# Retention sums computed transposed in column tiles of the attention sums' bank

**Profile.** How to read it: one execution, slowest core, us unless ns; L and a number is a source line. 1 busy time by engine, 2 the same in 40 slices (tenths; PEclk the granted TensorE clock), 3 DMA queues, 4 the chain that set the end, 5 groups by cost and what they waited for, 6 DMA issues and landing times.

```text
span 2629.7 us, 40769 instructions
## 1 busy us (share of the span) xinstructions
PE 2305.9 (88%) x12608; PEld 1378.9 (52%) x12608; DVE 1840.2 (70%) x3716; ACT 936.3 (36%) x1409; POOL 823.0 (31%) x788
## 2 busy tenths in 40 slices
PE   4889899897979889797988989798898989998876
PEld 2756555554545555454555545455554545555332
DVE  5746587686858768685876868587686858777333
ACT  1023333333434344333433433343343434343431
POOL 1212234242423423242432324243232424324112
PEclk8565799998989999999999989899998989999989
DMA  6020302213040221304021130402213040211111
GB/s 195 1 62 1 111 17 80 57 57 84 21 117 20 82 59 54 83 21 119 17 91 49 54 83 21 119 17 89 51 54 83 21 119 17 88 47 59 33 33 32
DMA packets 94337, 158.89 MB, mean 60 GB/s; under 512 B 9248, under 2 KB 38816, under 8 KB 89888
## 3 DMA queue, kind: packets, MB, share of 16 engines
q1 hardware_dynamic: 75680, 122.38, 15.9%
q10 hardware_dynamic: 18432, 33.56, 4.3%
HBM read 83.30 MB, written 39.06 MB: 47 GB/s over the span
## 4 chain that ended last, share of the span: by engine, by line
PE 49%; issue 26%; DVE 14%; POOL 6%; ACT 2%; DMA 2%; SPq 1%; DVEq 1%; POOLq 0%; ACTq 0%
PE psum L438 47%; POOL hid L1365 3%; DVE hid L997 2%; DVE rsc L838 2%; PE psum L444 2%; POOL gn L1339 1%; DVE mx L905 1%; DVE xn L780 1%; DVE hn L785 1%; DVE hid L1003 1%; DVE rot L794 1%; DMA d_w<-rows_T 1%; POOL rs L1356 1%; POOL U L1328 1%; DVE gn L863 0%
## 5 line engine op out<-in xcount | busy, mean ns | idle before, releaser
L1175 ACT ACTIVATE arena<-psum 128x1024 f32<-128x1024 f32 x512 | 524.5, 1024 | 950.6 <-PE psum L438 950.6
L1365 POOL TENSOR_TENSOR hid<-hid,wbc 128x512 f32<-128x512 f32 x256 | 340.6, 1330 | 1415.5 <-DVE hid L1003 1415.5
L905 DVE TENSOR_REDUCE mx<-psum 128x2 f32<-128x1024 f32 x512 | 624.3, 1219 | 212.9 <-PE psum L438 210.7
L438 PE MATMUL psum<-qr,krm 32*128 32x128 f32 x2048 | 304.4, 292 | 20.2 <-DVE U L852 20.2
L438 PEld LDWEIGHTS psum<-aqx,akx 26*128 26x128 f32 x1024 | 97.5, 187 | 419.6 <-issue 355.1
L438 PEld LDWEIGHTS psum<-vr,rsc 128*128 128x128 f32 x2048 | 288.0, 207 | 52.4 <-DVE rsc L838 26.6
L438 PE MATMUL psum<-hid,w_down 128*128 128x512 f32 x576 | 310.6, 625 | 1.3 <-POOL hid L1365 1.3
L438 PEld LDWEIGHTS psum<-qr,krm 32*128 32x128 f32 x2048 | 282.7, 202 | 54.3 <-DVE U L852 45.1
L997 DVE SCALAR_TENSOR_TENSOR hid<-hid,psum 128x512 f32<-128x512 f32 x288 | 196.6, 683 | 131.0 <-ACT hid L1222 131.0
L438 PE MATMUL psum<-arena,vt 128*9 128x512 f32 x2048 | 281.2, 622 | 1.8 <-ACT Os L1181 1.3
L438 PE MATMUL psum<-vr,rsc 128*128 128x17 f32 x2048 | 274.1, 267 | 7.2 <-DVE rsc L838 7.2
(11 more groups left out here) (175 smaller groups left out, 2908.7 us busy)
## 6 DMA issues: line engine op xcount, KB each, us to landing
wbc<-d_w ACTq DMA_DIRECT2D x128, 256.0 KB, 3.3
aqx<-aqp SPq DMA_DIRECT2D x16, 1024.0 KB, 4.6
akx<-akp SPq DMA_DIRECT2D x16, 1024.0 KB, 7.7
aqp<-d_aq SPq DMA_DIRECT2D x64, 192.0 KB
akp<-d_ak SPq DMA_DIRECT2D x64, 192.0 KB
d_aq<-aq_hi SPq DMA_DIRECT2D x32, 256.0 KB, 3.0
d_ak<-ak_hi SPq DMA_DIRECT2D x32, 256.0 KB, 3.8
x_in<-in_x SPq DMA_DIRECT2D x16, 256.0 KB, 9.0
```

Of the source, the lines that this page charges most:

```text
L438: return pe.matmul(o, l, r, start=start, stop=stop, **kw)
L905: v.tensor_reduce(mx[:, i, h:h + 2], pair(use), AX_X, ALU.max).then_inc(*read(use))
L1175: a.activation(PT[:, k:k + 2, :], pair(use), ACT.Exp).then_inc(*read(use))
L1365: p.tensor_tensor(t, t, wbc[:, e % WB, :], ALU.mult).then_inc(hidw.sem, 1)
```

**Old kernel.**

| | before |
|---|---|
| median of the runs | 2642.8 us |
| profiled execution, its own time | 2631.33 us |
| its span in the profile | 2629.7 us |
| TensorE busy | 2305.9 us (88%) |
| VectorE busy | 1840.2 us (70%) |
| ScalarE busy | 936.3 us (36%) |
| GpSimd busy | 823.0 us (31%) |
| mean granted TensorE clock | 0.919 |
| one step of the loop (starts of arena,vt at 1254.81 and 1261.07) | 6.26 us |
| TensorE idle ahead of the retention scores, released by VectorE's U (line 852) | 20.2 us |

**Reference program.**

```python
diff = idx[:, None] - idx[None, :]
mask = jnp.where(diff >= 0, jnp.exp(decay[:, None, None] * diff), 0.0)
mask = mask / jnp.sqrt(mask.sum(-1, keepdims=True))
q = (x @ Wq + bq).reshape(B, S, H, key_dim).transpose(0, 2, 1, 3)
k = ((x @ Wk + bk) * scaling).reshape(B, S, H, key_dim).transpose(0, 2, 1, 3)
v = x @ Wv + bv
qr = q * cos + _rotate_every_two(q) * sin
kr = k * cos + _rotate_every_two(k) * sin
qk = jnp.einsum('bhsd,bhtd->bhst', qr, kr) * mask
denom = jnp.clip(jnp.abs(qk.sum(-1, keepdims=True)), 1.0, None)
out = jnp.einsum('bhst,bhtd->bhsd', qk / denom, vr).transpose(0, 2, 1, 3)
mu = out.mean(-1, keepdims=True)
var = ((out - mu) ** 2).mean(-1, keepdims=True)
out = (out - mu) / jnp.sqrt(var + 1e-05)
```

**Patch.** The decay of queries and keys moves into the rotary tables, so that one causal mask serves all heads. The value weights and biases are centred per head once, at the start; the means of the group norm go. The retention sums come out transposed: the values are the stationary operand, the masked scores the moving one, and chunk c of head m is written to partitions 32c and columns 128m of the attention sums' bank, whose weights have 17 zero columns ahead. The products with the state are added there, too, per head. Each group of four heads is copied once, transposed once into bank 5, and read there by VectorE (attention) and ScalarE (retention).

```diff
-    diff = i[None, :] - i[:, None]
-    mask = np.where(diff[:, None, :] >= 0, np.exp(decay[None, :, None] * ...), 0.0)
+    causal = i[None, :] >= i[:, None]
...
+        "cos_q": cos * qdec, "sin_q": sin * qdec, "cos_k": cos * kdec, "sin_k": sin * kdec, "causal": causal,
...
# bank_uses
-        uses += [(f"U{n - 1}", 5)] * (n > 0) + [(f"rs{n}", 5)]
-        uses += [(f"mx{n}_1", 0), (f"mx{n}_0", 0)]
+        g, j = divmod(n, NT)
+        uses += [(f"mx{n}_1", 0)] + [(f"T{g - 1}", 5)] * (j == 1 and g > 0)
+        uses += [(f"mx{n}_0", 0), (f"rs{n}", 5)]
...
# TensorE
-            def earlier_chunks(b):
-                ...
-                    mm(bankof(use)[:, 0:H * DV1], qd[:, c, :], state[:, c - 1, :]).then_inc(*full(use))
...
             def ret_sums(b, h, joined):
-                for c in range(NT):
-                    ins_ = mm(bankof(use)[:, c * w:(c + 1) * w], rsc[:, h % 2, c * P:(c + 1) * P], vr[:, c, h, :])
-                ins_.then_inc(*full(use))
+                def part(c):
+                    return bankof(f"OU{g}")[SLOT * c:SLOT * c + DV1, m * P:(m + 1) * P]
+
+                for c in range(NT):
+                    ins_ = mm(part(c), vr[:, c, h, :], rsc[:, h % 2, c * P:(c + 1) * P],
+                              start=(m == 0 and not joined), stop=(c == 0), skip_group_check=True)
+                for c in range(1, NT):
+                    ins_ = mm(part(c), state[:, c - 1, h * DV1:(h + 1) * DV1], qd[:, c * P:(c + 1) * P],
+                              start=False, stop=True, skip_group_check=True)
+                if m == HG - 1:
+                    ins_.then_inc(*full(f"OU{g}"))
...
+            def sums_transposed(i, g, A):
+                pe.wait_ge(*bank_read(f"OU{g}", i))
+                ...
+                    pe.wait_ge(*bank_free(f"T{g}", i))
+                for k in range(NT):
+                    ins_ = pe.transpose(bankof(f"T{g}")[:, k * P:(k + 1) * P], Os[:, k * P:(k + 1) * P], ident[:])
...
# TensorE, the step: behind gate(c, u); the transposition at the end of the step goes
+                    if (A or Bs) and j == 1 and g:
+                        sums_transposed(i, g - 1, A)
                     if A and n:
-                        ret_sums(i, n - 1)
+                        ret_sums(i, n - 1, Bs)
...
-                    if Bs and j == 1 and g:
-                        att_out(b, g - 1)
...
# VectorE
-                                mask[:, h, :].unsqueeze(1).to_broadcast([P, NT, P]),
+                                causal[:].unsqueeze(1).to_broadcast([P, NT, P]),
...
-                v.tensor_tensor(Uv[:, :, h, :], Uv[:, :, h, :], part[:, :, 0:DV], ALU.add)
-                v.tensor_tensor(Us[:, :, h], Us[:, :, h], part[:, :, DV], ALU.add).then_inc(*read(use))
...
-            def group_means(b, g):
...
# VectorE, the step
-                    if A and n:
-                        ret_add(i, n - 1)
+                    if Bs and j == 1 and g:
+                        context(i, g - 1, A)
...
# ScalarE
-            def earlier_chunks(b):
...
+            def head_sums(i, g, A):
+                a.wait_ge(*bank_full(f"OU{g}", i))
+                ...
+                a.copy(Os[:], bankof(f"OU{g}")).then_inc(*read(f"OU{g}"))
+
+            def retention_sums(i, g, joined):
+                ...
+                    a.wait_ge(*ctx_done.count(i - 1, g + 1))
+                a.wait_ge(*bank_full(f"T{g}", i))
+                o = bankof(f"T{g}").rearrange("p (m c w) -> p c m w", m=HG, w=SLOT)
+                heads = slice(g * HG, (g + 1) * HG)
+                a.copy(Uv[:, :, heads, :], o[:, :, :, 0:DV])
+                a.activation(Us[:, :, heads], o[:, :, :, DV], ACT.Square).then_inc(*read(f"T{g}"))
...
# ScalarE, the step
-                        exps(b, n, 1)
-                        if n % NT == 0 and n:
-                            attention_sums(b, n // NT - 1)
+                        exps(b, n, 1, A)
+                    if (A or Bs) and n % NT == 0 and n:
+                        head_sums(i, n // NT - 1, A)
+                    if A and n % NT == 1 and n > NT:
+                        retention_sums(i, n // NT - 1, Bs)
...
# GpSimd
-                p.tensor_tensor(qd, qr[:].rearrange("p (i s) -> p i s", i=NT),
-                                qdec[:].unsqueeze(1).to_broadcast([P, NT, P]), ALU.mult).then_inc(qd_done.sem, 1)
...
-                p.tensor_tensor(sums, sums, mean.unsqueeze(3).to_broadcast([P, NT, HG, DV]),
-                                ALU.subtract).then_inc(gnp.sem, 1)
```

More of the change, by code:

```diff
@@ L48 @@
 MROWS = ROWS + 2
+OU = DV1 + DK1
 NEXT = 6
@@ L64, in shape_tables @@
     i = np.arange(P)
-    diff = i[None, :] - i[:, None]
-    mask = np.where(diff[:, None, :] >= 0, np.exp(decay[None, :, None] * np.maximum(diff, 0)[:, None, :]), 0.0)
-    qdec = np.repeat(np.exp(decay[:, None] * (i[None, :] + 1)), DK, axis=0)
-    kdec = np.repeat(np.exp(decay[None, :] * (P - 1 - i[:, None])), DK, axis=1) * DK ** -0.5
+    causal = i[None, :] >= i[:, None]
+    qdec = np.tile(np.repeat(np.exp(decay[:, None] * (i[None, :] + 1)), DK, axis=0), (1, NT))
+    kdec = np.tile(np.repeat(np.exp(-decay[:, None] * (i[None, :] + 1)), DK, axis=0), (1, NT)) * DK ** -0.5
     cdec = np.repeat(np.exp(decay * P), DK)[:, None]
-    slot = (np.arange(D)[:, None] // DK % HG == np.arange(HG)[None, :]) * DK ** -0.5
-    bd = (np.arange(D)[:, None] // DK == np.arange(H * DV1)[None, :] // DV1)
+    slot = (np.arange(D)[:, None] // DK % HG == np.arange(HG)[None, :])
+    bd = (np.arange(D)[:, None] // DK == np.arange(H * DV1)[None, :] // DV1) * cdec
     a = np.arange(S)
     sums = -np.expm1(decay[None, :] * (a[:, None] + 1)) / -np.expm1(decay)[None, :]
-    nrm = np.sqrt(sums).reshape(NT, P, H).transpose(1, 0, 2).reshape(P, NT * H)
+    floor = GN_EPS * sums.reshape(NT, P, H).transpose(1, 0, 2).reshape(P, NT * H)
     return {
-        "cos": cos, "sin": sin, "mask": mask.reshape(P, H * P), "qdec": qdec, "kdec": kdec, "cdec": cdec,
-        "slot": slot, "bd": bd, "nrm": nrm, "ident": np.eye(P), "iota": np.tile(np.arange(E), (P, NT)),
+        "cos_q": cos * qdec, "sin_q": sin * qdec, "cos_k": cos * kdec, "sin_k": sin * kdec, "causal": causal,
+        "cdec": cdec, "slot": slot, "bd": bd, "floor": floor, "ident": np.eye(P), "iota": np.tile(np.arange(E), (P, NT)),
     }
@@ L101, in bank_uses @@
     front = ["xnT", "hT", "rq", "rqs", "rk", "rks", "aq", "ak"] + [f"vg{c}" for c in range(NT)]
-    front += ["kT"] + [f"st{c}" for c in range(NT - 1)] + [f"in{c}" for c in range(1, NT)]
+    front += ["kT"] + [f"st{c}" for c in range(NT - 1)]
     uses = [(n, i % 2) for i, n in enumerate(front)]
     for n in range(H):
-        uses += [(f"U{n - 1}", 5)] * (n > 0) + [(f"rs{n}", 5)]
-        uses += [(f"mx{n}_1", 0), (f"mx{n}_0", 0)]
-    uses += [(f"U{H - 1}", 5), ("av", 1), ("mT", 0)]
+        g, j = divmod(n, NT)
+        uses += [(f"mx{n}_1", 0)] + [(f"T{g - 1}", 5)] * (j == 1 and g > 0)
+        uses += [(f"mx{n}_0", 0), (f"rs{n}", 5)]
+    uses += [(f"T{G - 1}", 5), ("av", 1), ("mT", 0)]
     uses += [("yT0", 2), ("yT1", 3), ("sp", 2)]
     for g in range(G):
-        uses += [(f"O{g}", 4)]
+        uses += [(f"OU{g}", 4)]
         for j in range(NT):
             uses += [(f"sc{g}{j}{half}", 2) for half in range(2)]
-            if j == 1 and g:
-                uses += [(f"OT{g - 1}", 2)]
-    uses += [(f"OT{G - 1}", 2), ("ctxT", 3), ("xp", 2), ("h2T", 3), ("lg", 2), ("wT", 3)]
+    uses += [("ctxT", 3), ("xp", 2), ("h2T", 3), ("lg", 2), ("wT", 3)]
     for u in range(UNITS):
@@ L146, in build @@
         ident = sb("ident", [P, P])
-        cos, sin = sb("cos", [P, S]), sb("sin", [P, S])
-        mask = sb("mask", [P, H, P])
-        qdec, kdec, cdec = sb("qdec", [P, P]), sb("kdec", [P, D]), sb("cdec", [P, 1])
+        cos_q, sin_q, cos_k, sin_k = (sb(n, [P, S]) for n in ("cos_q", "sin_q", "cos_k", "sin_k"))
+        causal, cdec = sb("causal", [P, P]), sb("cdec", [P, 1])
         slot = sb("slot", [P, HG])
         bd = sb("bd", [P, H * DV1])
-        nrm = sb("nrm", [P, NT * H])
+        floor = sb("floor", [P, NT * H])
         iota = sb("iota", [P, NT, E])
@@ L185, in build @@
         yT = rsc
-        U = sb("U", [P, NT, 2 * D + H])
-        Uv, Us = U[:, :, 0:2 * D].rearrange("p c (h v) -> p c h v", h=H), U[:, :, 2 * D:]
+        U = sb("U", [P, NT, 2 * D])
+        Uv, Us = U[:].rearrange("p c (h v) -> p c h v", h=H), sb("Us", [P, NT, H])
         gin = sb("gin", [P, NT, 2 * D])
@@ L256, in build @@
         st_done = sig("state_step_done", NT - 2)
-        cleared = sig("first_chunk_cleared", 1)
-        gnp = sig("group_norm_pool_step", 5 * G)
-        gnv = sig("group_norm_vector_step", 7 * G)
+        centred = sig("value_weights_centred", 0)
+        ctx_done = sig("context_done", G)
+        gnp = sig("group_norm_pool_step", 4 * G)
+        gnv = sig("group_norm_vector_step", 3 * G)
         m_done = sig("neg_max_step", 3)
@@ L330, in _ @@
                 ld(dst[:], ins[name])
```

(181 more changed lines are left out.)

84 lines of the change are left out of this document (22 added, 62 removed).

**Outcome.** Change in run time: +1.5%.

The changed kernel took 2686.89 us (median of four runs, 2684.18 to 2690.25), beside 2645.41 us for the kernel before in the same comparison: a ratio of 1.0152, with a 95% interval of 1.0115 to 1.019. It is slower by about 41 us, 1.5%.

The account below looks back on a forecast made before the run. The prediction took TensorE to bound the loop where the change acts. Its terms, -67 - 30 - 20 + 83 + 8 = -26 us, gave 2617 us, with a range of 2545 to 2690 us.

Parts of the forecast that it names:

- TensorE bounds the loop: In the 16-step loop, matmul groups follow without a gap, so what TensorE does less or waits more there is the time.
- The retention sums in column tiles run side by side: Per head, seven products of 128 columns in two waves take about 0.55 us instead of 0.81 us: 67 us less.
- The products with the earlier chunks go: At the loop's head, products with the earlier chunks' state go, 30 us, and some 20 us of short waits and copies.
- The end of the loop loses 8 us: Copying the sums now stands behind the last retention product, costing about 0.5 us x 16 = 8 us.
- A new stall of 1.85 us in 45 places: At step 4g+1 retention scores wait for ScalarE to free the shared bank, three times in 15 iterations: 83 us more.
- The sum: All terms together: -67 - 30 - 20 + 83 + 8 = -26 us, so about 2617 us.
- The strongest way to a slower kernel: Issue or shared bank holds short products at 0.81 us or above, stalls stay: about 2690 us; chance of slower 0.24.

**Why the forecast of a faster kernel was wrong.**

The main cause of the slower time is two new waits of TensorE in the loop, and the lower clock that follows them. In the first, the retention scores wait until ScalarE has read the transposed sums out of the bank that they now share (65.7 us in 45 places). In the second, the attention's max scores wait for VectorE's row maxima, which come late because GpSimd delivers the next sequence's norm factors late (47.4 us, 3.3 us before). With both taken away by reordering alone, ScalarE reading the sums ahead of its second exponential and GpSimd computing the factors ahead of the group-norm scaling, the same work took 2488.93 us instead of 2686.89 us. So the change holds a gain of 157 us against the kernel before (2645.91 us beside it), and the two waits cost 198 us; the forecast had 109 us of gain and 83 us of cost.

Of these 198 us the profiles of the two kernels name both halves. TensorE's idle time for the two releasers fell from 113.1 us (65.7 + 47.4) to 13.0 us (0.5 + 12.5), by 100 us. Its busy time for the same 14,064 instructions fell from 2277.7 to 2181.0 us, by 97 us. The clock accounts for that: a mean of 0.898 over 2682.3 us falls 274 us short of the full clock, one of 0.932 over 2482.8 us falls 169 us short, 105 us less (an estimate from the two means).

Point by point:

- *TensorE bounds the loop.* Right. Every wait added to it or taken from it moved the time by at least its own length.
- *The retention sums in column tiles run side by side, 0.55 us for seven products, 67 us less in all.* The mechanism was right and the 0.55 us, too (0.56 us measured). The term was too large: with a longer gap ahead of the products and some hundredths elsewhere, an undisturbed step takes 6.16 us instead of 6.26 us, which over 256 steps is 26 us. The Trainium skill, page "TensorEngine Tiling (Array Packing)", section "Key Properties", says that tiles load weights and multiply in parallel, and that a change of the tiling mode drains TensorE. The trace agrees with the first by 0.56 us for 14 records; the 0.09 us of extra gap ahead of the products would fit the second, which no run here isolates.
- *The products with the earlier chunks go, 30 us, and some 20 us of short waits.* Right: 30.2 us of busy time with 8.0 us of idle ahead of it, and 20.2 us of waits for VectorE's additions, are gone.
- *The end of the loop loses 8 us, as the copy of the sums stands behind the last retention product.* Right in kind: TensorE waited 11.8 us for that copy, and 0.7 us before.
- *A new stall of 1.85 us in 45 places, 83 us, because ScalarE frees the shared bank only behind its second exponential.* The place, the count and the releaser were right. It measured 1.46 us, 65.7 us in all. The rows that the forecast names add up to 1.78 us, not 1.85 us; of the rest, ScalarE's exponential, copy and square overlap by some 0.1 us each, and the exponential started 0.03 us behind the end of TensorE's work and not 0.20 us.
- *The sum: gains of 117 us, costs of 83 and 8 us, so 26 us less.* This is the step that failed. It priced the stall by its idle time only. With this stall alone taken away (ScalarE reads the sums first) the changed kernel took 2551.73 us, 135 us less, for 65.0 us less idle: 83.1 us of the matmuls' own busy time went with it. A wait for ScalarE put into the kernel before, at the same place and with nothing else changed, cost 83 us for a net 28 us of idle (40.0 us more for the exponentials, 12.5 us less for VectorE's additions), and TensorE's busy time grew by 76.7 us. Behind one stall of 1.46 us the granted clock was 0.50 for 3.43 us. The Trainium skill, page "TensorE: Matmul & The Clock Gate", section "HAM oscillation — how this bites in real kernels", describes DMA waits of about 3 to 5 us that throttle the clock each time the loop comes round, so that the transition is paid at every one of them. The trace agrees that the price recurs with the waits, but it shows the lower clock behind waits of 1.46 us and less, and not behind each of them.
- *The second wait was missed,* a term that the sum left out altogether. The change moved GpSimd's group-norm scaling one step later, into the step in which it computes the next sequence's norm factors, and ahead of them. A 2.9 us power operation and the rest of the scaling thus delayed the factors, VectorE idled 44.0 us for them (3.8 us before), its row maxima came late, and TensorE waited 47.4 us for those (3.3 us before). With the factors computed first, the changed kernel took 2591.42 us, 95 us less.
- *The strongest way to a slower kernel, short products that do not overlap, about 2690 us.* That the time was nearly met is luck, as it did not come by that way: the products overlap, and without the two waits the kernel is faster than before by 5.9% (ratio 0.9413, interval 0.9379 to 0.9447).

The gain that the change holds was also under-counted, 109 us forecast and 157 us measured. From the retention output's matmuls to the first transposition behind the loop, an iteration of the kernel before took 112.2 us in the mean of 16, the changed one 118.8 us, and the one without the two waits 106.5 us: 90 us of gain over 16 iterations. From there to the next iteration's retention output it was 38.1 us in the mean of 15 before, and 35.1 us in both others: another 44 us, for which the sum had no term. That part is told below; its cause is not shown.

**What to carry to other kernels.**

Price a new wait on the bounding engine by its idle time and by the lower clock that can follow it: here the two were about equal, 100 and 97 us, and for a wait put alone into the kernel before they were 28 and 77 us. When two uses are put into one buffer, look at where in its own queue the reader that frees it stands; a short read placed behind a long operation holds up the next use. Here moving it ahead cost nothing, as ScalarE was idle there. When an operation moves to another step, look at what else its engine owes in that step.

**What the runs showed that was not expected.**

Waits of TensorE as short as 0.89 to 1.46 us were followed by stretches at the lower clock (0.52 for 3.50 us behind a wait of 0.89 us, 0.50 for 3.43 us behind one of 1.46 us; the lower level is 1.2 GHz) with TensorE busy before and after. It happened at some places and not at others: behind 26 of 42 waits of about 0.9 us, 34 of 42 of 1.46 us, and none of 68 of 0.3 us that began at full clock. What sets the places apart is open.

At the head of the loop VectorE used to start late. The waits of the kernel before, on VectorE and then on TensorE:

```profile
DVE rot L820 <- issue: 64.6, 9, 8.2
```

```profile
PE psum L438 <- DVE rot L820: 25.9, 10, 6.9
```

Before, that place of VectorE also waited for TensorE, 31.6 us in 4 places. After the change it waits for TensorE alone but for 1.4 us, and TensorE hardly for it:

```profile
DVE rot L841 <- PE psum L440: 68.1, 12, 7.9
```

```profile
PE psum L434 <- DVE rot L841: 3.0, 3, 1.2
```

VectorE executes 2939 instructions instead of 3716, and the second instruction queue (q14) moves 17 packets instead of 91. The same holds in every run of the changed kernel (17 packets) and in the kernel before with the added wait (91 packets, and 79.2 us for the row of 64.6 us). That VectorE's shorter loop spares it the loading of code when the loop jumps back would fit these rows, but no run tried it alone, so this is not shown.
